# First batch's norm and features reordered on VectorE, and the first TensorE fills split into four gated parts

### What is the reference?

```python
def _L0_attn_ref(x, w_qkv, w_out, b_out, gamma, beta):
    for l in range(depth):                       # 6
        residual = x
        h = _layernorm(x, gamma[l], beta[l])
        qkv = h @ w_qkv[l]
        q, k, v = jnp.split(qkv, 3, axis=-1)
        q = jax.nn.softmax(q, axis=1)
        k = jax.nn.softmax(k, axis=2)
        context = jnp.einsum('bic,bjc->bij', k, v)
        out = jnp.einsum('bic,bij->bjc', q, context)
        x = out @ w_out[l] + b_out[l] + residual
    return x

x = _layernorm(x + _L0_attn_ref(x, ...))
x = _layernorm(x + _L0_xattn_ref(ctx_1024, x, ...))   # self attention, cross attention, feed-forward
x = _layernorm(x + _L0_ffn_ref(x, ...))
```

### What was edited?

On VectorE the statistics of batch 1 move behind the first norm of batch 0, and the norm of batch 1 moves behind the features of batch 0. On TensorE the first fills go from 20 and 4 (the 4 behind the arrival of batch 0's tokens) to 14, then 2 behind that arrival, 1 behind batch 0's aggregated statistics, and 1 behind its power.

```diff
--- before.py
+++ after.py
@@ -390,10 +390,6 @@
     dve.wait_ge(s.eps_set, 4 * B)
     dve.wait_ge(s.x_stats_done[0], 1)
     dve.bn_aggr(m.mv[0][:, :], m.x_stats[0][:, :]).then_inc(s.x_aggr_done, 1)
-    dve.wait_ge(s.own_in, 16)
-    dve.bn_stats(m.x_stats[1][:, 0:6], m.xin[:, 1, :]).then_inc(s.x_stats_done[1], 1)
-    dve.wait_ge(s.x_stats_done[1], 1)
-    dve.bn_aggr(m.mv[1][:, :], m.x_stats[1][:, :]).then_inc(s.x_aggr_done, 1)
 
     def moments(b, l):
 
@@ -467,7 +463,10 @@
                                  spread(m.col[:, C_HEAD:C_HEAD + HS], P), ALU.add, ALU.mult).then_inc(s.kT_ready, 1)
 
     norm(0, 0)
-    norm(1, 0)
+    dve.wait_ge(s.own_in, 16)
+    dve.bn_stats(m.x_stats[1][:, 0:6], m.xin[:, 1, :]).then_inc(s.x_stats_done[1], 1)
+    dve.wait_ge(s.x_stats_done[1], 1)
+    dve.bn_aggr(m.mv[1][:, :], m.x_stats[1][:, :]).then_inc(s.x_aggr_done, 1)
     for k, first, second in half_steps():
         if second:
             kmax(*second)
@@ -488,6 +487,8 @@
             norm(*first)
         if first[1] < DEPTH:
             features(*first)
+        if k == 0:
+            norm(1, 0)
         if second:
             weighted_queries(*second)
 
@@ -811,9 +812,13 @@
             pe.matmul(m.banks[b][:, bank, 2 * P:], m.fill[:, 0:P], m.fill[:, 0:2 * P], start=True, stop=True)
 
     pe.wait_ge(s.fill_set, 1)
-    keep_warm(1, 1, 20)
+    keep_warm(1, 1, 14)
     pe.wait_ge(s.tokens_in, 16)
-    keep_warm(1, 1, 4)
+    keep_warm(1, 1, 2)
+    pe.wait_ge(s.x_aggr_done, 1)
+    keep_warm(1, 1, 1)
+    pe.wait_ge(s.rstd_done[0], 1)
+    keep_warm(1, 1, 1)
     pe.wait_ge(s.ident_set, 2)
 
     def features(b, l):
```

### What did one profiled run look like?

How to read it: one execution, slowest core, us unless ns; L and a number is a source line. 1 busy time by engine, 2 the same in 40 slices (tenths; PEclk the granted TensorE clock), 3 DMA queues, 4 the chain that set the end, 5 groups by cost and what they waited for, 6 DMA issues and landing times.

```text
span 104.9 us, 1966 instructions; the slowest of 8 cores (103.9 to 104.9 us)
## 1 busy us (share of the span) xinstructions
PE 84.5 (81%) x645; PEld 62.2 (59%) x647; DVE 60.7 (58%) x210; ACT 62.5 (60%) x220; POOL 33.6 (32%) x89
## 2 busy tenths in 40 slices
PE   5998988898888988895888976978796789798810
PEld 3786767576675766664367434725634569496710
DVE  1434766667657666566196268549629806427572
ACT  3606654866658654572089459869959974454510
POOL 6580623463134523653400002302300402642610
PEclk9999999999999999999999999999999999999995
DMA  1398999610000000000000000000000000000001
GB/s 35 123 241 142 338 265 254 234 37 3 0 0 0 0 0 0 6 0 0 0 0 0 6 0 0 3 0 3 0 6 0 0 0 0 0 6 0 0 0 50
DMA packets 1894, 4.60 MB, mean 44 GB/s; under 512 B 214, under 2 KB 860, under 8 KB 1884
## 3 DMA queue, kind: packets, MB, share of 16 engines
q1 hardware_dynamic: 1728, 4.21, 14.4%
q10 hardware_dynamic: 156, 0.27, 0.7%
HBM read 4.34 MB, written 0.13 MB: 43 GB/s over the span
## 4 chain that ended last, share of the span: by engine, by line
PE 57%; DVE 21%; ACT 11%; issue 5%; POOL 3%; DVEq 0%; POOLq 0%
PE psum L806 17%; PE psum L803 8%; PE psum L811 7%; ACT ek L632 5%; PE psum L850 5%; PE psum L955 4%; PE psum L974 4%; DVE hT L422 4%; DVE nkmax L427 3%; ACT prob L727 3%; PE psum L983 3%; POOL rstd L349 3%; PE psum L1018 3%; DVE stats L496 2%; PE psum L961 2%
## 5 line engine op out<-in xcount | busy, mean ns | idle before, releaser
L727 ACT ACTIVATE prob<-psum,negmax 128x128 f32<-128x128 f32 x64 | 17.3, 398 | 4.7 <-DVE negmax L511 4.5
L349 POOL TENSOR_TENSOR rstd<-mv,minus_half 128x1 f32<-128x1 f32 x9 | 5.0, 552 | 34.0 <-DVE mv L498 34.0
L511 DVE TENSOR_REDUCE negmax<-psum 128x4 f32<-128x512 f32 x16 | 10.3, 678 | 9.3 <-PE psum L955 9.3
L811 PE MATMUL psum<-fill 128*128 128x256 bf16 x73 | 12.3, 327 | 1.2 <-DVE fill L386 1.2
L275 POOL TENSOR_TENSOR rstd<-var,minus_half 128x1 f32<-128x1 f32 x12 | 6.6, 550 | 17.6 <-DVE var L407 17.6
L632 ACT ACTIVATE ek<-psum,nkmax 128x128 f32<-128x128 f32 x12 | 4.4, 368 | 12.4 <-DVE nkmax L427 12.4
L961 PE MATMUL psum<-ident,prob 128*128 128x128 f32 x64 | 9.9, 278 | 1.2 <-ACT prob L727 1.1
L811 PEld LDWEIGHTS psum<-fill 128*128 128x128 bf16 x73 | 8.5, 118 | 4.0 <-DVE fill L386 1.2
L961 PEld LDWEIGHTS psum<-ident,prob 128*128 128x128 f32 x64 | 7.2, 141 | 2.7 <-ACT prob L727 2.7
L422 DVE TENSOR_SCALAR hT<-psum,own 128x128 f32<-128x128 f32 x12 | 4.9, 410 | 6.2 <-PE psum L803 6.2
L806 PE MATMUL psum<-w_layer,hT 128*128 128x128 f32 x24 | 5.8, 322 | 2.8 <-DVE hT L422 2.8
(11 more groups left out here) (132 smaller groups left out, 196.8 us busy)
## 6 DMA issues: line engine op xcount, KB each, us to landing
w<-in_w SPq DMA_DIRECT2D x2, 512.0 KB, 14.2
row<-in_rows SPq DMA_DIRECT2D x1, 896.0 KB, 12.6
w_layer<-in_w_layer SPq DMA_DIRECT2D x1, 768.0 KB, 9.4
w_layer<-in_w_layer SPq DMA_DIRECT2D x2, 256.0 KB, 3.5
w_att<-in_w_att SPq DMA_DIRECT2D x1, 512.0 KB, 10.6
w_layer<-in_w_layer ACTq DMA_DIRECT2D x1, 256.0 KB, 3.3
context<-in_context SPq DMA_DIRECT2D x1, 128.0 KB, 4.0
out<-result SPq DMA_DIRECT2D x2, 64.0 KB, 1.6
```

The source lines that it names most:

```text
L349: pool.tensor_tensor(m.rstd2[b][:, :], m.mv[b][:, 1:2], m.minus_half[:, :], ALU.pow).then_inc(s.rstd2_done[b], 1)
L511: dve.tensor_reduce(m.negmax[b][:, HS * r:HS * r + HS], m.banks[b][:, r, :].rearrange("p (j n) -> p j n", j=HS), AX.X, ALU.max, negate=Tru ...
L727: last = act.activation(m.prob[b][:, h, :], m.banks[b][:, r, P * j:P * j + P], ACT.Exp, bias=m.negmax[b][:, h:h + 1])
L811: pe.matmul(m.banks[b][:, bank, 2 * P:], m.fill[:, 0:P], m.fill[:, 0:2 * P], start=True, stop=True)
```

### How fast was the old version?

| | |
|---|---|
| median of 3 runs | 106.85 us (106.8 to 107.25) |
| the profiled execution | 106.72 us, span of its slowest core 104.9 us |
| ends of cores 0 to 7 | 104.7, 104.0, 104.9, 104.3, 103.9, 104.2, 104.8, 104.9 us |
| mean granted TensorE clock, cores 0 to 7 | 0.993, 0.999, 0.989, 1.000, 0.999, 0.997, 0.996, 1.000 |
| busy on the slowest core | PE 84.5, ACT 62.5, DVE 60.7, POOL 33.6 us |
| chain of waits, share of the span | PE 57%, DVE 21%, ACT 11%, issue 5%, POOL 3% |

### Did it help?

Faster: a run takes 0.65% less time than it did.

The changed kernel took 106.25 us, median of 23 executions, beside 106.9 us for the kernel before in the same session: ratio 0.9935, 95% interval 0.9923 to 0.9946. In a second session it took 106.22 beside 106.7 us: ratio 0.9946 (0.9929 to 0.9964). The prediction was 106.3 us.

What follows compares the result with a forecast made beforehand. The prediction took the slowest core's first key product to bound the kernel. The late core would gain 0.35 to 0.7 us, taken as 0.55, with perhaps 0.1 us lost to later powers: 106.3 us, range 105.8 to 106.95.

Steps and rivals of the forecast that it cites:

- A delay of the first key product is carried to the end: All cores: a delay before the first key product passes almost one to one through thirteen chained half steps; only the slowest counts.
- On a core with a low clock the fills hold the transposition, and the change gains 0.35 us, not 0.8, since six more fills then hold the product: Core 2, TensorE: transposition starts near 5.5 instead of 6.3 us, but six later fills hold the key product to about 7.1.
- On a core with a late second batch the new order gives back 0.55 us and perhaps 0.1 more: Core 7, VectorE: first norm waits from 5.20 to 5.76 us behind the second batch's statistics; the change returns that 0.55 us.
- GpSimd's later powers may cost 0.1 us: Late-batch core: GpSimd's second power and what follows it move later, which may cost 0.1 us.
- Sum of 0.55 us, 106.3 us: Whole kernel: the late core gains 0.35 to 0.7 us, by how long its clock stays low; 0.55 taken, giving 106.3 us.
- The way to a slower kernel: pauses between the fills put off the rise of the clock, near 107.4 us: One core's TensorE: half-speed fills, transposition and products cost more than the cut gives, near 107.4 us; chance of slower 0.11.

### Why was the prediction right, and where a size was off?

The main cause of the measured gain (106.9 to 106.25 us, 0.65 us) is that the latest of the eight cores starts its first key product earlier. In the second session the slowest core's end, in the middle of the executions, fell from 104.9 us to 104.45. Before the change a core could be late for either of two reasons. Its clock was still low, so that 24 fills took until 6.5 us; or its second batch arrived late, and VectorE worked through that batch's statistics ahead of the first norm. Each part of the change takes away one reason and leaves the other:

- With VectorE's new order alone the ratio to the kernel before was 1.0002 (0.9994 to 1.0011): in its profile three cores still ran 24 fills until 6.5 us and issued the first product at 7.21 to 7.46.
- With the new fills alone it was 0.999 (0.9973 to 1.0008), and a core with a late second batch issued its first product at 7.06. Six of the twelve executions took 107.66 to 109.06 us, so that the median of all was 107.25 us, beside 106.67 for the kernel before.
- With both it was 0.9935 and 0.9946 in two sessions.

After the change the latest core of a profile (first product at 7.10 us) was late for a third reason: the statistics of its first batch began only at 4.46 us, as its tokens came late.

Of the prediction's steps:

- **A delay of the first key product is carried to the end.** Right where the clock is up by about then: from that product to its end a core took 97.4 to 97.7 us, in a profile of either kernel with no core far behind.
- **On a core with a low clock the fills hold the transposition, and the change gains 0.35 us, not 0.8, since six more fills then hold the product.** Right. From the start of the norm to the first product such a core took 2.37 us before (5.11 to 7.48) and 2.01 after (4.84 to 6.85 on one core, 5.21 to 7.22 on another): 0.36 us. With three fills in place of the six the product followed the features by 0.05 us instead of 0.62.
- **On a core with a late second batch the new order gives back 0.55 us and perhaps 0.1 more.** Right in mechanism, a little short: from the power result to the first product, core 7 took 2.09 us before (5.20 to 7.29); after the change a core with the power result at 5.21 had its first product at 6.54, in 1.33 us. That is 0.76, on a core whose clock was up. The core after the change whose second batch came as late as 5.47 had begun its first norm at 4.75.
- **GpSimd's later powers may cost 0.1 us.** They cost nothing that shows: what they feed, the second batch's norm and transposition, ends within the stretch of 97.4 to 97.7 us, which stayed the same.
- **Sum of 0.55 us, 106.3 us.** Measured 0.65 us (106.9 to 106.25) and 0.48 us (106.7 to 106.22). That it came so near is in part luck: the low-clock core's gain of 0.36 us and the late-batch core's of 0.76 lie to either side, and which core is the latest changes from one execution to the next.
- **The way to a slower kernel: pauses between the fills put off the rise of the clock, near 107.4 us.** This term was mis-sized. A late rise happened on core 3 in the first profiled execution of the changed kernel, which took 109.05 us; VectorE began the statistics of its tokens at 4.07 us. Timeline of its TensorE:

```profile
5.43 0.40 PE L812 MATMUL psum<-fill 128*128 128x256 bf16 x1 [0.32 <-POOL rstd L310]
5.90 0.44 PE L804 MATMUL psum<-ident,xn 128*128 128x128 f32 x1
6.14 1.49 PE L812 MATMUL psum<-fill 128*128 128x256 bf16 x6
7.42 0.64 PE L807 MATMUL psum<-w_layer,hT 128*128 128x128 f32 x2
...
12.56 0.63 PE L807 MATMUL psum<-w_layer,hT 128*128 128x128 f32 x2
...
16.40 0.49 PE L807 MATMUL psum<-w_layer,hT 128*128 128x128 f32 x2 [0.27 <-DVE hT L418]
```

Its first product at 7.42 would by itself mean an end near 104.9 us (7.42 + 97.5); it ended at 107.3. The lower level went on until about 14 us, through the first half step and into the second, and cost 2.4 us; the prediction had put this way only 0.5 us above the kernel before. In the first session 3 of 23 executions of the changed kernel took 107.94 to 110.39 us, each with one core far behind, in the second none of 6; none of 57 of the kernel before took more than 107.5. The medians hide this: the mean of all 23 fell from 106.94 to 106.62 us, by 0.33 and not by 0.65.

That fewer fills with longer pauses put off the rise was shown by running 7 fills instead of 14 ahead of the tokens: all eight cores issued the first product at the lower level, and the kernel took 108.69 us. Of core 3 it is likely, not shown, that its pause of 0.32 us ahead of the last fill was the reason: core 4 of the same execution paused there for 0.24 us, and its first products took 0.39 us, at the upper level. Which of the two new waits or the smaller number of fills makes the rise late stays open too.

The Trainium skill's page "TensorE: Matmul & The Clock Gate", section "What's actually happening", says that the throttled state is the default and that activity releases it. The traces agree: with half the fills ahead of the tokens, 7 of them in 1.68 us and then a pause of 1.08, one core was still at the lower level at 12.43 us. The same section puts the cost of the ramp below 1% of a typical kernel's span; core 3 paid 2.4 us of 107.3, 2.2%, so here the measurement decides.

### What carries over to other kernels?

When the time is that of the slowest of several cores, list the first product of every core and ask of each late one what held it: two causes that take turns hide each other, and mending one of them shows nothing. Fills that keep TensorE busy should end just before the real work is there, but a fill taken out where the work then comes late leaves a pause, and that can cost far more than the fill (0.36 us won on a core with a low clock, 2.4 lost on the core whose clock then rose late). Take out fills only together with what makes the work they wait for arrive early, and look at every execution, not at the median alone.

### What was not expected of the hardware?

A late rise of the clock can cost more than half a microsecond at the start. On core 3 of the changed kernel's first profile TensorE paused for 0.32 us among the first fills and then stayed at the lower level until about 14 us, although it was busy nearly all the time from 5.9 us on. The windows of that core show stretch in us, its length, busy us with the number of instructions (of PE, PEld, DVE, ACT, POOL, where PEld is TensorE's weight loads), granted clock, DMA share, GB/s:

```profile
4.20:5.90 1.70, 1.31 (x5) 0.34 (x4) 0.84 (x4) 1.09 (x5) 0.56 (x1) 1.00 0.03 2
5.90:8.90 3.00, 3.00 (x13) 2.33 (x13) 1.65 (x6) 0.48 (x3) 2.50 (x6) 1.00 0.98 237
8.90:12.30 3.40, 3.38 (x14) 2.73 (x14) 1.22 (x5) 1.62 (x7) 0.25 (x1) 1.00 0.92 238
```

TensorE was busy 6.38 of the 6.40 us from 5.90 to 12.30, and yet the products at 12.56 us took 0.63 us. With 7 instead of 14 fills ahead of the tokens one core stayed low as long, while the other seven had risen by 11.00 us; what makes the difference isn't shown. The granted clock of the windows reads 1.00 throughout, so it doesn't tell the two levels apart here; the pace of equal matmuls does: 0.63 us for this pair of products against 0.49.
